# A third PSUM bank for the attention scores in place of the row scores, and another order of the row tiles

**Trace summary.** One profiled execution on the slowest core, in us unless ns is written; L12 is line 12 of the kernel. 1 busy time (PEld: TensorE's weight loads), 2 busy tenths in 40 slices (PEclk: granted clock), 3 DMA queues, 4 the chain that ended last, 5 costly groups with the idle time before them and its releaser, 6 DMA issues. The chain is left out here.

```text
span 2840.9 us, 41353 instructions
## 1 busy us (share of the span) xinstructions
PE 2720.8 (96%) x14360; PEld 1830.7 (64%) x14360; DVE 1729.6 (61%) x3134; ACT 1599.8 (56%) x2825; POOL 465.8 (16%) x333
## 2 busy tenths in 40 slices
PE   6899999999999999999999978999999999999998
PEld 5446556556556546556555536788888888888886
DVE  6655665565566566556655624656666666666665
ACT  2555665665665665665665654545555555555553
POOL 4122223322322222322222231000000000000000
PEclk9999999999999999999999998999999999999999
DMA  4121123212212212222131140001010100100000
GB/s 117 38 46 53 25 53 89 46 39 83 46 53 68 46 53 68 46 69 71 28 94 35 46 156 30 1 38 38 8 37 7 37 22 29 37 7 37 7 22 15
DMA packets 40499, 130.51 MB, mean 46 GB/s; under 512 B 6777, under 2 KB 16129, under 8 KB 35073
## 3 DMA queue, kind: packets, MB, share of 16 engines
q1 hardware_dynamic: 36112, 112.59, 14.6%
q0 software_dynamic: 4208, 15.73, 2.1%
HBM read 43.89 MB, written 33.55 MB: 27 GB/s over the span
## 5 line engine op out<-in xcount | busy, mean ns | idle before, releaser
L1478 DVE TENSOR_REDUCE row_max<-bank 128x1 f32<-128x512 f32 x1024 | 657.6, 685 | 401.8 <-PE bank L830 391.5
L1234 ACT ACTIVATE prob<-bank 128x512 f32<-128x512 f32 x1024 | 556.7, 596 | 251.2 <-PE bank L881 248.3
L863 PE MATMUL bank<-prob,v 128*32 128x512 f32 x2048 | 494.0, 603 | 0.0
L863 PE MATMUL bank<-prob,ones 128*32 128x512 f32 x2048 | 493.4, 603 | 0.0
L830 PE MATMUL bank<-stack 96*128 96x512 f32 x1024 | 392.7, 451 | 15.3 <-DVE row_max L1478 6.4
L881 PE MATMUL bank<-stack 98*128 98x512 f32 x1024 | 377.9, 438 | 22.0 <-ACT prob L1234 12.0
L1969 ACT ACTIVATE z<-z,norm_shift,norm_scale 128x512 f32<-128x512 f32 x256 | 199.5, 779 | 265.9 <-DVE h_lo L2019 261.5
L1958 ACT ACTIVATE z<-z,norm_shift,norm_scale 128x512 f32<-128x512 f32 x256 | 199.3, 778 | 231.1 <-DVE h_lo L2004 166.4
L830 PEld LDWEIGHTS bank<-stack 96*128 96x128 f32 x1024 | 185.4, 189 | 221.3 <-issue 138.1
L2004 DVE TENSOR_TENSOR h_lo<-z,h_hi 128x512 fp32r<-128x512 f32 x256 | 176.7, 690 | 230.9 <-ACT h_hi L1960 230.8
L881 PEld LDWEIGHTS bank<-stack 98*128 98x128 f32 x1024 | 187.0, 190 | 137.2 <-ACT prob L1234 64.2
(11 more groups left out here) (238 smaller groups left out, 4503.0 us busy)
## 6 DMA issues: line engine op xcount, KB each, us to landing
stack<-qk_parts SPq DMA_DIRECT2D x192, 256.0 KB, 4.9
xin<-x SPq DMA_DIRECT2D x8, 1024.0 KB, 5.7
x<-x SPq DMA_DIRECT2D x8, 1024.0 KB, 5.0
tokens_after_attention<-x SPq DMA_DIRECT2D x8, 1024.0 KB, 3.9
x_normed<-tokens_normed SPq DMA_DIRECT2D x8, 1024.0 KB, 4.8
tokens<-tokens_after_attention SPq DMA_DIRECT2D x8, 1024.0 KB, 4.8
out<-tokens POOLq DMA_DIRECT2D x16, 512.0 KB, 3.2
normed_sum_over_batches<-xn_padded POOLq DMA_DIRECT2D x7, 1024.0 KB, 12.0
```

Source lines behind the costliest of these rows:

```text
L863: last = pe.matmul(O[half][col:col + HD, :], ones[:, 0:HD] if i else v[:, t, h * HD:(h + 1) * HD], prob[:, u % 4, ab, :], start=t == 0, st ...
L1234: act.activation(prob[:, u % 4, ab, :], T[ab].tile[:, :], ACT.Exp, scale=HEAD_SCALE)\
L1478: dve.tensor_reduce(mx[:, h % 2, t, half:half + 1], M[MAX_BANK[(h, t, half)]].tile[:, :], AXX, ALU.max).then_inc(M[MAX_BANK[(h, t, half)]] ...
```

**Old kernel.**

- time, median of 3 runs: 2842.91 us (2841.36 to 2847.22)
- the profiled execution: 2842.5 us, span 2840.9 us
- busy, share of the span: PE 96%, PEld 64%, DVE 61%, ACT 56%, POOL 16%
- 220 to 1500 us, slices of 160 us: PE 154.1 to 157.3 busy, DVE 91.6 to 99.0, ACT 93.7 to 103.1
- 1644 to 1700 us (end of the last batch): PE 41.91 of 56, ACT 29.42

**Computes.**

```python
x = x + conv_ref(gn(x), ...)
...
qkv = jnp.einsum('bchw,oc->bohw', x, qkv_w) + qkv_b[None, :, None, None]
attn = jax.nn.softmax(jnp.einsum('bnd,bmd->bnm', q, k) / jnp.sqrt(jnp.float32(hd)), axis=-1)
attn_out = jnp.einsum('bnm,bmd->bnd', attn, v)
L_hat = 2.0 / lam_max * L - jnp.eye(N, dtype=L.dtype)
v_diff = v
for _ in range(K_STEPS):
    v_diff = jnp.einsum('nm,bmd->bnd', L_hat, v_diff)
out = alpha * attn_out + (1.0 - alpha) * v_diff
out = jnp.einsum('bchw,oc->bohw', out, proj_w) + proj_b[None, :, None, None]
```

**Patch.** Bank 6 goes from the ring of the row scores, which keep banks 0 and 1, to the ring of the scores. That ring now hands its three banks out in turn to v pieces, folded v pieces, diffusions and single scores, so that a unit's two scores stand in banks n and n+1 modulo 3. `ROW_HALVES` puts the 32 row halves of each pair at other places, the first `turn` of a pair comes one unit earlier, two q/k projections go one unit earlier, and three stages of the window blocks likewise.

```diff
-TURN_AT = 10
+TURN_AT = 9
...
-SECOND_QUAD_AT = dict(zip((0, 2, 4, 6), QK))
-FIRST_QUAD_AT = dict(zip((34, 36, 38, 42), QK))
+SECOND_QUAD_AT = dict(zip((0, 2, 4, 5), QK))
+FIRST_QUAD_AT = dict(zip((34, 36, 37, 42), QK))
...
-BLOCKS_AT = ((8, 9, 11, 12), (13, 14, 16, 17), (18, 19, 21, 22), (24, 25, 27, 28), (29, 30, 32, 33),
-             (34, 35, 37, 38), (40, 41, 43, 44), (45, 46, 47, 48), (49, 51, 53, 54))
+BLOCKS_AT = ((8, 9, 11, 12), (13, 14, 16, 17), (18, 19, 21, 22), (24, 25, 27, 28), (29, 30, 31, 33),
+             (34, 35, 37, 38), (40, 41, 43, 44), (45, 46, 47, 48), (49, 50, 52, 53))
...
-ROW_HALVES = (("3010", "0000", "0111", "0001", "0230", "0200", "2010", "0000", "0032", "0010", "0000", "0000", "0300", "0302", "0000", "0000"),
-              ("0000", "0010", "0032", "0011", "0010", "2000", "2021", "0001", "0100", "3200", "0100", "1010", "2011", "0100", "1000", "0000"),
-              ("0000", "0000", "0030", "2030", "0020", "1100", "1020", "1000", "2000", "2010", "1000", "2100", "0110", "2300", "0000", "0000"),
-              ("0000", "0000", "1002", "3014", "0002", "1030", "0100", "1000", "0030", "0200", "0100", "1100", "0200", "1000", "2000", "0000"))
+ROW_HALVES = (("2020", "0200", "0001", "1200", "0020", "0200", "0112", "0000", "0110", "2001", "0011", "0000", "1010", "1021", "0100", "0000"),
+              ("0000", "0400", "0200", "2000", "0002", "0012", "0101", "0200", "0000", "2120", "0001", "1020", "0100", "2101", "0100", "0000"),
+              ("0000", "0000", "0220", "2101", "0101", "0202", "0101", "0011", "0010", "2001", "0102", "0010", "1010", "1020", "1000", "0000"),
+              ("0000", "0000", "1031", "0101", "1042", "3010", "0011", "0100", "0100", "2000", "1000", "2000", "1000", "1021", "0000", "0000"))
...
-            keys = [[] for _ in range(3)]
+            keys = [[] for _ in range(2)]
...
-                            MAX_BANK[(2 * pair + r // (2 * NT), r // 2 % NT, r % 2)] = count % 3
-                            keys[count % 3].append(("rows", 2 * pair + r // (2 * NT), r // 2 % NT, r % 2))
+                            MAX_BANK[(2 * pair + r // (2 * NT), r // 2 % NT, r % 2)] = count % 2
+                            keys[count % 2].append(("rows", 2 * pair + r // (2 * NT), r // 2 % NT, r % 2))
...
+            order = [("v", g) for g in range(4)] + [("fold", a) for a in range(4)]
+            order += [("diffuse", c, s) for c in range(CT) for s in range(2)]
+            order += [("score", pair, u, ab) for pair in range(PAIRS) for u in range(UNITS) for ab in range(2)]
+            keys = [[] for _ in range(3)]
+            for n, key in enumerate(order):
+                SCORE_BANK[key] = n % 3
+                keys[n % 3].append(key)
...
-        M = [Uses(sem(f"max{k}_ready"), sem(f"max{k}_free"), bank[(0, 1, 6)[k]], keys) for k, keys in enumerate(max_keys())]
-        T = ring("score", 2, score_keys())
+        M = [Uses(sem(f"max{k}_ready"), sem(f"max{k}_free"), bank[k], keys) for k, keys in enumerate(max_keys())]
+        T = [Uses(sem(f"score{k}_ready"), sem(f"score{k}_free"), bank[(2, 3, 6)[k]], keys) for k, keys in enumerate(score_keys())]
+
+        def T_of(*key):
+
+            return T[SCORE_BANK[key]]
...
-                    T[ab].wait_free(pe, b, ("score", pair, u))
-                    pe.matmul(T[ab].tile[:, :], stack[s][0:STACK, 1, t * P:(t + 1) * P],
+                    T_of("score", pair, u, ab).wait_free(pe, b, ("score", pair, u, ab))
+                    pe.matmul(T_of("score", pair, u, ab).tile[:, :], stack[s][0:STACK, 1, t * P:(t + 1) * P],
                               stack[s][0:STACK, 0, half * HALF:(half + 1) * HALF], start=True, stop=True)\
-                        .then_inc(T[ab].ready, 1)
+                        .then_inc(T_of("score", pair, u, ab).ready, 1)
...
+                if u == 2:
+                    K[1].wait_drained(pe, 0, (0, 0, 1))
```

More of the change, by code:

```diff
@@ L391, in max_keys @@
                         if place == BETWEEN and u == TURN_AT:
-                            MAX_BANK[("turn", 2 * pair)] = count % 3
-                            keys[count % 3].append(("turn", 2 * pair))
+                            MAX_BANK[("turn", 2 * pair)] = count % 2
+                            keys[count % 2].append(("turn", 2 * pair))
                             count += 1
                         if place == BETWEEN and u == LAST_TURN_AT:
-                            MAX_BANK[("turn", 2 * pair + 1)] = count % 3
-                            keys[count % 3].append(("turn", 2 * pair + 1))
+                            MAX_BANK[("turn", 2 * pair + 1)] = count % 2
+                            keys[count % 2].append(("turn", 2 * pair + 1))
                             count += 1
                         for r in halves:
-                            MAX_BANK[(2 * pair + r // (2 * NT), r // 2 % NT, r % 2)] = count % 3
-                            keys[count % 3].append(("rows", 2 * pair + r // (2 * NT), r // 2 % NT, r % 2))
+                            MAX_BANK[(2 * pair + r // (2 * NT), r // 2 % NT, r % 2)] = count % 2
+                            keys[count % 2].append(("rows", 2 * pair + r // (2 * NT), r // 2 % NT, r % 2))
                             count += 1
             return keys
+        SCORE_BANK = {}
         def score_keys():
[L406 to L416, removed]
+            order = [("v", g) for g in range(4)] + [("fold", a) for a in range(4)]
[5 more added lines that the diff above has]
+                keys[n % 3].append(key)
             return keys
@@ L421, in post_keys @@
             return keys + [(stage, *at) for n in sorted(stages) for stage, at in stages[n]]
-        def ring(name, first, keys):
-            return [Uses(sem(f"{name}{k}_ready"), sem(f"{name}{k}_free"), bank[first + k], keys[k]) for k in range(2)]
-        M = [Uses(sem(f"max{k}_ready"), sem(f"max{k}_free"), bank[(0, 1, 6)[k]], keys) for k, keys in enumerate(max_keys())]
-        T = ring("score", 2, score_keys())
+        M = [Uses(sem(f"max{k}_ready"), sem(f"max{k}_free"), bank[k], keys) for k, keys in enumerate(max_keys())]
+        T = [Uses(sem(f"score{k}_ready"), sem(f"score{k}_free"), bank[(2, 3, 6)[k]], keys) for k, keys in enumerate(score_keys())]
+        def T_of(*key):
+            return T[SCORE_BANK[key]]
         O = bank[4:6]
@@ L560, in turn @@
                 if ahead:
-                    T[1].wait_drained(sp, b, ("fold", 3))
+                    T_of("fold", 3).wait_drained(sp, b, ("fold", 3))
                     load(b + 1)
@@ L565, in turn @@
                         shift_out(b, 2 * pair + 2 + ab)
-                    T[1].wait_drained(sp, b, ("score", pair, UNITS - 1))
+                    T_of("score", pair, UNITS - 1, 1).wait_drained(sp, b, ("score", pair, UNITS - 1, 1))
                     for s in (2 * pair, 2 * pair + 1):
@@ L616, in _ @@
             turn(B - 1, True, False)
-            T[1].wait_drained(sp, B - 1, ("score", PAIRS - 1, UNITS - 1))
+            T_of("score", PAIRS - 1, UNITS - 1, 1).wait_drained(sp, B - 1, ("score", PAIRS - 1, UNITS - 1, 1))
             for e in TAIL_WEIGHTS:
@@ L669, in unfold_rows @@
                 for s in range(2):
-                    T[s].wait_drained(pool, b, ("diffuse", c, s))
+                    T_of("diffuse", c, s).wait_drained(pool, b, ("diffuse", c, s))
                 if c:
@@ L795, in project_v @@
             def project_v(b, g):
-                T[g % 2].wait_free(pe, b, ("v", g))
+                T_of("v", g).wait_free(pe, b, ("v", g))
                 for t in range(2):
                     n = slice((2 * g + t) * P, (2 * g + t + 1) * P)
-                    last = three(T[g % 2].tile[:, t * C:(t + 1) * C],
+                    last = three(T_of("v", g).tile[:, t * C:(t + 1) * C],
                                  [(xh[:, k, n], xl[:, k, n], wh[:, k, 2 * C:], wl[:, k, 2 * C:]) for k in range(CT)], 0)
-                last.then_inc(T[g % 2].ready, 1)
+                last.then_inc(T_of("v", g).ready, 1)
             def project_fold(b, a):
@@ L805, in project_fold @@
                     pe.wait_ge(fl_made, (b + 1) * CT)
-                T[a % 2].wait_free(pe, b, ("fold", a))
+                T_of("fold", a).wait_free(pe, b, ("fold", a))
                 for u in range(FT):
                     n = slice((a * FT + u) * P, (a * FT + u + 1) * P)
-                    last = three(T[a % 2].tile[:, u * C:(u + 1) * C],
+                    last = three(T_of("fold", a).tile[:, u * C:(u + 1) * C],
                                  [(foldh[:, k, n], foldl[:, k, n], wh[:, k, 2 * C:], wl[:, k, 2 * C:]) for k in range(CT)], 0)
-                last.then_inc(T[a % 2].ready, 1)
+                last.then_inc(T_of("fold", a).ready, 1)
             def diffuse(b, c, s):
                 if c == 0 and s == 0:
-                    for a in (2, 3):
-                        T[a % 2].wait_drained(pe, b, ("fold", a))
-                T[s].wait_free(pe, b, ("diffuse", c, s))
+                    for a in (1, 2, 3):
```

(40 more changed lines are left out.)

**Outcome.** New time over old: 1.0342, so slower.

The changed kernel is slower: 2938.93 us (2935.75 to 2947.19, 4 runs) against 2842.14 us (2840.89 to 2847.22, 4 runs), a ratio of 1.0342 with a 95% interval of 1.0316 to 1.0367. That is 97 us more.

What follows compares the result with a forecast made beforehand. The prediction took TensorE to bound the attention phase and summed 2843 - 30 (third score bank) + 12 (lost row bank) + 4 (turns) = 2829 us, with a range of 2806 to 2850 us.

Steps and rivals of the forecast that it cites:

- TensorE bounds the attention phase, and no matmul is added or removed: Attention phase: only what leaves or enters TensorE's own stream counts, and the change leaves its matmuls as they are.
- The third score bank takes 30 us away: Scores waiting for an exp: a third bank frees a unit's first score and shortens the second's wait, 30 us less.
- 45 of 76.2 us as real: Score waits for an exp, 169 times, 76.2 us: 45 us counted as real, since weight loads overlap earlier matmuls.
- The lost row bank adds 12 us: Row scores: bursts of three or four halves stand one maximum earlier, though the new order breaks up bursts; 12 us more.
- The case that I named for the slower side: VectorE falls behind with two banks: 148 waits grow 0.25 us each (+37), score waits give -20, ending at 2860 us; slower 0.20.
- The new order costs 4 us, through the turns: Turns: in two of four pairs the last row half stands directly before the turn, in one it moves away; 4 us more.
- the moved projections and window stages are free: Attention phase: the moves of the window stages and projections were taken as zero.

**Why the prediction was wrong.**

The main cause of the 97 us is the PSUM bank that the row scores lost. (Row scores are the scores computed once more with rows as partitions, for VectorE to take the row maxima from; `ROW_HALVES` sets their order.) With two banks instead of three, a third row score in a burst can't start before VectorE has read the first one's bank, and the burst goes on at the pace of the row maxima: two row scores in 1.28 us, where three had been issued within 0.70 us. TensorE bounds this phase, so such waits lengthen it. With that bank merely taken away, and given to nobody, the kernel took 3001.75 us (+163) in the old order and, in the new order, 58 us more than with three; with the exchange of banks alone, in the old order, it took 2992.65 us (+154). With each maximum read from half of its columns (424 ns in place of 691) the changed kernel fell from 2938.93 to 2870.52 us; how much of that a kernel with three banks for the row scores would gain too was not tried.

How the 97 us split depends on which half of the change comes first. On the old banks the new order costs 73 us, and the exchange of banks then only 23 us more; on the old order the exchange costs 154 us, and the new order then gives 57 us back. What holds on every path is that taking the row bank costs, 58 or 163 us, and that the third score bank gives back less, 35 or 9 us. The order costs only where the row scores keep three banks.

Point by point:

- *TensorE bounds the attention phase, and no matmul is added or removed.* Right: the number of matmuls from the first score to the last stayed the same, 9156 and 9158 records, and the phase took 1697 us in place of 1605 us.
- *The third score bank takes 30 us away.* Right in mechanism: in the new order the scores' wait for an exp fell to 30.4 us from 80.6 us without that bank, and the time by 35 us. That the size fits is in part luck. It was worked out from the waits of the old order, by taking 45 of 76.2 us as real; only 12.0 of the 76.2 us stood before matmuls and the rest before weight loads, and in that order the same bank was worth 9 us, with its waits down from 56.5 to 16.2 us.
- *The lost row bank adds 12 us.* This step failed. It measured 58 us in the new order and 163 us in the old one. I had one more maximum's wait in a few long bursts in mind and started from the 51.9 us that the waits amounted to. But three banks had hidden nearly every third row score of a burst: in the old order 131 of 142 started within 0.4 us of the second, and a wait that is hidden isn't in the list. With two banks none did. The third row scores alone start 0.73 us later on average in the old order, 104 of the 163 us, and in the new order, which has 52 of them, 0.53 us later, 28 of the 58 us. More than half of the waits in the changed kernel stand before the first or second row score of a burst, where a bank still holds the burst before. In all, the waits rose from 148 to 338 times and from 51.9 to 172.5 us, weight loads and matmuls counted together; with the old order and two banks there were 480 of them, 329.0 us. I also overlooked a burst of three, "1031", and that neighbouring places run together into one burst. The case that I named for the slower side had the same 148 waits, each a little longer, and so ended at 2860 us.
- *The new order costs 4 us, through the turns; the moved projections and window stages are free.* This step failed too, and on the path through the old banks it is the larger miss. The order alone, with the old banks, took 2912.37 us, 73 us more; with the banks exchanged it saves 57 us (from 2992.65 to 2938.93 us, each over its own kernel before). An order of row tiles is fitted to a number of banks: this one keeps most bursts at one or two, at the price of leaving score pairs uncovered, which two score banks pay for and three pay less for. What part of the 73 us each wait carries isn't separated; longer idle times stood before scores (+24 us), turns (+17, and 19 more without a named cause), row scores (+16) and window transposes (+19), and most of them overlap with running matmuls: from the first score to the last, the time with no matmul running grew by 30 us. With the projections and window stages put back alone the changed kernel was 14 us slower, so that their move was a gain of 14 us there.
- *What I didn't count: the clock.* The granted clock of the span fell from 0.986 to 0.976. Both levels being 2.4 and 1.2 GHz, this is 2 x 0.014 x 2841 = 80 us at the lower level before and 2 x 0.024 x 2935 = 141 us after; 61 us more at half speed cost up to 30 of the 97 us. Where it was followed, it came behind a burst: in 8 us of row scores at the pace of the maxima TensorE issued 19 matmuls, and in the 5 us behind them the clock was 0.51 and an attend matmul took 1.06 us in place of 0.59 us. The Trainium skill's page "TensorE: Matmul & The Clock Gate", Part 1, has a clock gate that passes all or half of the pulses by how busy TensorE has been recently. The trace agrees, with 1.00 in the 9 us of 59 matmuls ahead of the burst and 0.51 behind it. The clock doesn't make up the cost of the row bank: by the same count over all runs of each kernel (medians 0.987 and 0.9835) it carries at most 13 of the 163 us in the old order. Of the order's 73 us it carries at most 23 (0.9795). How much of the loss would remain at a full clock was not measured by itself, so these are bounds and not measurements.

By one path the sum is 2842 + 73 (the order, on the old banks) + 58 (the row bank taken) - 35 (the third score bank) = 2938 us. I had + 4, + 12 and - 30.

**What to carry to other kernels.**

A wait list shows only the waits that the present buffers don't hide, so the price of taking a buffer away can't be scaled up from it: count the bursts that are as long as the present ring is deep, and charge each with a full time of the reader. Here the old order had 142 of them at 0.68 us, 97 us, where the bank cost 163 us, and the new order 52, 36 us, where it cost 58 us. The count is too low both times, as bursts that follow closely wait for each other too, but it is of the right size, where my estimate from the wait list was 12 us. Count bursts in the stream as the engine runs it, across the places where the order is written down. And when a bank and the order around it move together, test both alone: the order that saves 57 us on the new banks costs 73 us on the old ones.

**What the runs showed of the hardware.**

- The clock can fall in a stretch in which TensorE is never shown idle for long. In the burst that was followed, TensorE was shown busy for 6.49 of 8 us, with 19 matmuls, and no single gap between its matmuls was over 0.55 us; the granted clock was 0.88 in it and 0.51 in the next 5 us, though TensorE had work all that time.
- The busy share alone doesn't show the slack, as a matmul that is held at its bank is shown as a longer one: the row scores had a median of 494 ns in the changed kernel, against 398 ns before.
- A shorter wait is not a shorter time by as much: 40 us less idle before the scores gave 9 us in the old order, 50 us less gave 35 us in the new one. Of those 40 and 50 us, only about 6 us each time stood before the matmuls, the rest before weight loads.
